# Moving the second half of a look-ahead layer norm from a body's third step to its fourth

**Profiler page.** How to read it: one execution, slowest core, us unless ns; L and a number is a source line. 1 busy time by engine, 2 the same in 40 slices (tenths; PEclk the granted TensorE clock), 3 DMA queues, 4 the chain that set the end, 5 groups by cost and what they waited for, 6 DMA issues and landing times.

```text
span 1346.6 us, 25684 instructions
## 1 busy us (share of the span) xinstructions
PE 1162.5 (86%) x7570; PEld 721.5 (54%) x7571; DVE 986.0 (73%) x2389; ACT 595.2 (44%) x1243; POOL 501.4 (37%) x491
## 2 busy tenths in 40 slices
PE   6559999899889989989989989997268989989991
PEld 2225666556656656555665655665234555555550
DVE  6364895985876796797588587887767766666767
ACT  2416457346545626634744663553322233333320
POOL 0524243234332342243323334122269924444303
PEclk9779999899989989979989998997569999999996
DMA  9101010010110002001001011032334212222226
GB/s 362 35 0 40 1 40 27 17 49 17 34 48 21 31 4 65 18 17 50 28 23 49 17 34 47 19 111 65 119 117 130 87 36 41 50 42 45 37 55 202
DMA packets 62510, 74.92 MB, mean 56 GB/s; under 512 B 11188, under 2 KB 54844, under 8 KB 61636
## 3 DMA queue, kind: packets, MB, share of 16 engines
q1 hardware_dynamic: 55220, 63.64, 14.4%
q0 software_dynamic: 6144, 8.92, 3.9%
q10 hardware_dynamic: 1040, 1.05, 0.2%
HBM read 47.37 MB, written 26.49 MB: 55 GB/s over the span
## 4 chain that ended last, share of the span: by engine, by line
PE 52%; DVE 22%; issue 14%; POOL 4%; ACT 4%; DVEq 2%; DMA 2%; SPq 1%; POOLq 0%; ACTq 0%
PE bank L513 22%; PE bank L1009 6%; PE bank L886 4%; PE bank L849 3%; PE bank L870 3%; PE bank L1019 3%; PE bank L1043 3%; DVE arena L1540 2%; POOL arena L1448 1%; PE bank L878 1%; PE bank L824 1%; POOL consts L1440 1%; DVE arena L1969 1%; PE bank L744 1%; DVE arena L1525 1%
## 5 line engine op out<-in xcount | busy, mean ns | idle before, releaser
L513 PE MATMUL bank<-arena 128*128 128x512 f16 (+3 forms) x2592 | 535.3, 361 | 26.2 <-DVE arena L1835 16.9
L513 PEld LDWEIGHTS bank<-arena 128*128 128x128 f16 (+1 forms) x2592 | 248.9, 102 | 282.3 <-issue 25.9
L1009 PE MATMUL bank<-arena 128*128 x720 | 175.1, 387 | 20.8 <-issue 20.2
L1401 POOL TENSOR_TENSOR arena<-arena 128x512 f32<-128x512 f32 x31 | 40.0, 1292 | 287.9 <-DVE arena L1641 287.9
L1929 DVE SCALAR_TENSOR_TENSOR arena<-bank,gate_w,arena 128x256 f32 x240 | 104.6, 477 | 27.8 <-issue 26.4
L1009 PEld LDWEIGHTS bank<-arena 128*128 x720 | 68.7, 99 | 91.5 <-issue 29.4
L1019 PE MATMUL bank<-arena 128*128 x720 | 88.6, 273 | 0.6 <-DVE arena L1969 0.3
L1019 PEld LDWEIGHTS bank<-arena 128*128 128x128 f16 x720 | 70.2, 98 | 23.2 <-issue 3.4
L870 PE MATMUL bank<-arena 64*128 64x65 f32 x512 | 57.7, 298 | 23.9 <-DVE arena L1602 23.7
L886 PE MATMUL bank<-arena 128*128 128x65 f32 x512 | 77.4, 314 | 0.0
L1332 ACT ACTIVATE arena<-bank 128x512 f32<-128x512 f32 x60 | 35.8, 597 | 89.9 <-PE bank L1009 89.9
(11 more groups left out here) (263 smaller groups left out, 2191.2 us busy)
## 6 DMA issues: line engine op xcount, KB each, us to landing
arena<-in_ew SPq DMA_DIRECT2D x32, 384.0 KB, 3.0
arena<-in_x SPq DMA_DIRECT2D x10, 512.0 KB, 4.6
res_dram<-arena SPq DMA_DIRECT2D x9, 512.0 KB, 3.2
arena<-res_dram SPq DMA_DIRECT2D x32, 128.0 KB, 2.0
tok_dram<-arena SPq DMA_DIRECT2D x32, 128.0 KB, 1.9
tok_rows<-arena SPq DMA_DIRECT2D x32, 128.0 KB, 1.8
x_res<-arena SPq DMA_DIRECT2D x32, 128.0 KB, 1.8
arena<-x_res SPq DMA_DIRECT2D x8, 512.0 KB, 5.5
```

What stands on the lines that cost most here:

```text
L513: mm = eng.matmul(o, xa if w_moving else wa, wa if w_moving else xa, start=start and n == 1, stop=stop and n == last)
L1009: mm = pe.matmul(o, row_of(w[wi][:, :, at:at + EI]), tok_groups[:, bass.ds(g, 1), xi, k, :, :].rearrange("p g b n -> p (g b) n"), start=(n ...
L1401: nc.gpsimd.tensor_tensor(o, o, mh_g, ALU.mult).then_inc(out_chain, 1)
```

**Starting point.**

| | us |
|---|---|
| time, median of 3 runs | 1343.99 (1343.19 to 1349.69) |
| the profiled execution's own time | 1348.38 |
| its span | 1346.6 |
| TensorE matmul busy | 1162.5 (86%) |
| VectorE busy | 986.0 (73%) |
| ScalarE busy | 595.2 (44%) |
| GpSimd busy | 501.4 (37%) |

**Computes.**

```python
h = _layernorm(x) * (1 + ca) + sa          # modulated input norm
x = x + ga * mixer(h)                      # residual: h + the branch, gated by ga
h = _layernorm(x) * (1 + cb) + sb
x = x + gb * experts(h)

def mixer(x, ...):
    xn = _layernorm(x, ln_g, ln_b)         # second norm
    x_t, r_t = xn @ W_up_l.T + b_up_l, xn @ W_up_r.T + b_up_r
    x_c = silu(causal_conv_feat(x_t, conv_w, conv_b))
    x_skip = x_c @ W_skip.T + b_skip
    q, k, v = ...                          # from x_c, x_c and x_t
    i_pre, f_pre = soft_cap(x_c @ W_i.T + b_i), soft_cap(x_c @ W_f.T + b_f)
    o = sigmoid(x_t @ W_o.T + b_o)
    h = o * scan(q, k, v, i_pre, f_pre)    # the recurrence, done in chunks of 128 tokens
    out = (per_head_layernorm(h) + x_skip) * silu(r_t)
    return out @ W_down.T + b_down + x
```

**Change tried.** The statistics of the first norm (`layer_norm_in` on VectorE, `rstd_a` on ScalarE) stay in the third step. The normed values and the second norm's statistics (`layer_norm_h`), `rstd_b`, the second norm's values (`layer_norm_out`), GpSimd's residual and the queue's store of it with the next load of `x` go to the fourth, at the same places of the step's order. GpSimd also waits at the end of `split_r` for its own last write.

```diff
 LN_STEP = 2
+MOD_STEP = 3
@@ sync
-                    if b.has_front and s == LN_STEP:
+                    if b.has_front and s == MOD_STEP:
                         after_residual(b.g + 2)
@@ scalar
                     if t1:
                         head_squares(t1[2], t1[3])
-                    if front and s == LN_STEP:
+                    if front and s == MOD_STEP:
                         rstd_b(b.g + 2)
@@ gpsimd
                 nc.gpsimd.tensor_copy(r16[odd][32:32 + H, :], mid).then_inc(r_ready, 1)
+                pool.wait_ge(r_ready, g + 1)
-                    if b.has_front and s == LN_STEP:
+                    if b.has_front and s == MOD_STEP:
                         residual(b.g + 2)
```

**After the run.** Run time went up by 5.2%.

With the change the kernel takes 1416.12 us (median of 4 runs, 1413.31 to 1419.97), against 1345.35 us for the kernel before on the same chip: a ratio of 1.0524, interval 1.0483 to 1.0564. It is slower by some 71 us, and the time lies 6 us above the range that was given. The profiled execution took 1418.19 us, its span is 1416.4 us.

A forecast was written before the change was run, and what follows sets the result against it. The prediction took VectorE's work ahead of the fourth step's softmax to delay TensorE's next-body bias matmul 5 to 6 us, plus about 3 us of slow clock: 5.5 to 8.5 us a body, seven bodies, 38 to 60 us; 1390 us, range 1360 to 1410.

The forecast's parts named there:

- the third step has a wait to give back: Third step's end: TensorE's first score matmul of the fourth step waits 3.74 us for ScalarE's softmax; the change frees it.
- about 12 us would come to stand in front of the softmax: Fourth step, VectorE between mix and softmax: 5.4 + 4.4 us more, and about 2.7 us of stretching beside GpSimd's residual.
- TensorE and VectorE would come to this point 6.4 us earlier: Fourth step: both engines arrive some 6.4 us earlier, with 3.74 us of wait and some 2.6 us of slow matmuls freed.
- the chain from softmax to the first bias matmul has no slack: Fourth step's end: next body's first bias matmul takes the bank ScalarE drains last, behind softmax, skip copy and keys; no slack.
- this matmul comes 5 to 6 us later in a body: TensorE's first bias matmul of the next body: 5 to 6 us later than before the change.
- about 3 us to the slow clock: TensorE, after a wait of over 10 us at the fourth step's end, loses about 3 us a body to half-clock matmuls.
- The other side: VectorE's work fits under TensorE's fourth-step key matmuls; only 6.3 us a body counts, about 1300 us; faster by over 0.5%: 0.12.
- A late normed input: Follow-up rival: input late for TensorE's transposes in the next first step; with the last pass behind the router, 1416 us or more.
- The wait that the change adds on GpSimd: Follow-up rival: the wait ending GpSimd's gate-row split holds up its next passes, 0.2 us or more a body, 1347 us or more.

**Why the prediction was right in direction and short in size.**

The main cause of the 71 us: the moved work stands ahead of the router on VectorE in the fourth step. The router's maximum comes 11.5 us later behind the mix, ScalarE's softmax waits for it, the drains behind the softmax wait in ScalarE's order, and TensorE's first bias matmul of the next body, which takes the bank that is drained last, waits 10.6 to 11.8 us a body where it waited 0.3 to 0.6; behind the last loop body the score matmul waits 9.4 us instead. With the change kept and only the norm's last pass (3.3 us) put behind the router, that wait fell to 7.2 to 7.5 us and the time from 1416.1 to 1392.4 us; the pass was then the later for TensorE's transposes, and nothing waited for it. Moving the second and third of GpSimd's residual passes, beside which VectorE's passes ahead of the router run longer, to a later place cut the wait to 7.7 to 9.3 us and the time to 1398.5 us. The 5.4 us of the norm's first passes were not put behind the router in any run; that they cost time by the same path is read from the trace.

- That the third step has a wait to give back, and that it is TensorE's wait for the softmax: right. 14.9 us of waits went to nothing. The prediction's 3.74 us was the longest of the six waits; their mean is 2.5, the stretch to the fourth step's scores became 2.5 us shorter, and the first body has no such wait.
- That about 12 us would come to stand in front of the softmax (5.4 + 4.4 + 2.7, which makes 12.5): 11.5 were measured, 5.4 of the norm's first passes, 3.2 of its last pass, and 2.9 of passes that run longer beside GpSimd's residual. With GpSimd's two later passes moved out of the way, these shrank by 2.9 us in all.
- That TensorE and VectorE would come to this point 6.4 us earlier: 5.0 us in one loop body (its fourth step runs from 391 to 416 us before, from 416 to 448 us after; the next points are on the same body). TensorE's way from the third step's first mix matmul to the fourth step's scores went from 26.70 to 24.19 us and its busy time in the fourth step from 24.05 to 21.52; VectorE's way from that mix matmul to the end of its mix in the fourth step went from 43.5 to 38.4 us.
- That the chain from softmax to the first bias matmul has no slack: not quite. In the kernel before, ScalarE's second key drain behind the softmax waited for TensorE's key matmul:

```profile
412.98 0.70 ACT L1148 ACTIVATE arena<-bank,arena 128x512 f32<-128x512 f32 x1
414.76 0.69 ACT L1148 ACTIVATE arena<-bank,arena 128x512 f32<-128x512 f32 x1 [1.08 <-PE bank L513]
```

  With the change this wait is gone, and from softmax to bias matmul it takes 2.36 us (445.68 to 448.04) where it took 3.55 (412.23 to 415.78). So 1.2 us of the delay cost nothing.
- That this matmul comes 5 to 6 us later in a body: it did, by 11.5 - 5.0 - 1.2 = 5.3 us in this body and 5.8 in the mean of five loop bodies. The chain was right; that the number was met is in part luck, as the 1.4 us that came back less than counted were offset by the slack that was not counted.
- The step that failed is the sum behind it: "about 3 us to the slow clock" on top, and then 5.5 to 8.5 us a body, with 1390 us as the likeliest. By the prediction's own terms the sum was 8 to 9 us a body (5 to 6 and about 3); its lower end left the slow clock out. But the slow clock came after each of the six waits of over 10 us, and it cost 3.7 us a body: in the stretch from 448 to 511 us TensorE was busy 59.1 us at a mean granted clock of 0.93, and the same stretch before took 55.3 us at 1.00.
- The rest of the miss is that one body was taken for all seven. The first body had no wait in its third step to give back, and lost 11.2 us; the last loop body lost 11.7 us, as the slow matmuls behind its own wait, after the loop, come on top; the five between them lost 9.5 us each. That makes 70.5 us, where the sum allowed 60 at most.
- The other side, that VectorE's work would fit under TensorE's key matmuls: it did not. TensorE had finished the fourth step at 437.4 us in the same body, the router's maximum came at 445.5.

Two rivals fell. A late normed input: no wait stands ahead of the transposes in the loop of the changed kernel, nor in that of the three kernels that moved parts of it. The wait that the change adds on GpSimd: alone it measured a ratio of 0.9986 (0.9958 to 1.0013).

On the clock: in the changed kernel the granted clock was 1.00 of full speed, the level of 2.4 GHz, from 415.88 to 418.00 us, where the 16 score matmuls took 1.71 us; it was 0.50, the level of 1.2 GHz, from 449.86 to 453.00 us, where the same matmuls took 3.09 us, soon behind the 10.64 us in which TensorE stood idle. The Trainium skill, "TensorE: Matmul & The Clock Gate", Part 1 on the clock gate, says that the clock has these two states and depends on how busy TensorE has been recently; the trace agrees, since the slow matmuls follow the idle 10.64 us.

**What to carry to other kernels.**

Work moved to a step with spare time on its engine still costs time where it stands ahead of what other engines wait for in that step: look for the next result that leaves the engine (here the router's maximum), follow it through the order of the engine that takes it (here ScalarE's drains), and try the work behind it. Here that took back 3.4 us a body for one pass of 3.3 us. None of the kernels measured here was clearly faster than the one before; the last pass alone in the fourth step and behind the router, with the rest left in the third, was not run. Count a stall of TensorE with the slow matmuls that follow it, and read the gain over all passes of a loop, not from the one with the longest wait. Moving one pass (here the last one, 1359.7 us against 1416.1 for the whole change) shows how much of a move is needed to free the wait, and what the rest only costs.

**What the runs showed of the hardware.**

- Some of VectorE's passes are held until a GpSimd pass beside them ends, others are not touched. VectorE, and under it GpSimd, in the timeline of the changed kernel:

```profile
437.05 0.68 DVE L1638 TENSOR_REDUCE arena<-arena 128x8 f32<-128x512 f32 x1
437.76 1.11 DVE L1639 TENSOR_TENSOR arena<-arena 128x8 f32<-128x8 f32 x1
438.80 0.47 DVE L1677 SCALAR_TENSOR_TENSOR arena<-arena,mod 128x256 f32<-128x256 f32 x1
439.31 2.44 DVE L1679 SCALAR_TENSOR_TENSOR arena<-arena,mod 128x256 f32<-128x256 f32 x1
```

```profile
436.51 2.35 POOL L1358 TENSOR_TENSOR arena<-arena,mod 128x1024 f32<-128x1024 f32 x1
438.93 2.54 POOL L1360 TENSOR_TENSOR arena<-arena 128x1024 f32<-128x1024 f32 x1
```

  The reduction, with one input, ran beside the first GpSimd pass in 0.68 us, the time it takes in the fourth step before, with GpSimd idle (0.69). The pass with two inputs behind it (L1639, 128x8 values) took 1.11 us and ended at 438.87, as GpSimd's pass ended at 438.86; without GpSimd beside it the same pass took 0.17 us. The next one (L1677), also with two inputs, started at 438.80, just ahead of the second GpSimd pass at 438.93, and took 0.47 us; the one after (L1679) took 2.44 us, till 441.75, where GpSimd ended at 441.47, and 0.48 us with GpSimd's pass moved away. The four of the norm's last pass, with one input, took 3.26 us beside GpSimd's passes on the mixer output and 1.79 us when they were put behind the router, with one GpSimd pass of 0.83 us beside them. The Trainium skill, "GPSIMD Engine Reference", section "Specifications", says that GpSimd shares its memory interfaces with VectorE, with contention for VectorE instructions that have two inputs in that memory or run in a 2-port mode; the trace agrees for those with two inputs, by 1.11 against 0.17 us and 2.44 against 0.48 us. One tensor input alone does not spare a pass: with GpSimd's two later passes moved, they ran beside the router, and there a `TENSOR_SCALAR` of 128x40 with one tensor input took 2.39 us, till 440.38, as GpSimd's pass ended at 440.34; with the change, with GpSimd idle, it took 0.25 us.
- Waits of the same length did not always end in slow matmuls. With only the last pass moved, the scores behind a wait of 2.72 us took 1.71 us in one body, and those behind a wait of 2.70 us took 3.09 us in the body before it. With the whole change, the waits of 10.6 to 11.8 us were followed by slow matmuls in every loop body.
